# Value products of branch B four heads at a time, and a new sharing of the first sequence's preparation

### What does this kernel compute?

```python
x = L0_attn_x                                   # 32 sequences, 256 x 128
xn = layernorm(x)
out = x + attention_A(xn) + ffn_B(xn)

# A: 16 heads of 8, biases, causal softmax, output product
q, k, v = heads(xn @ Wq + bq), heads(xn @ Wk + bk), heads(xn @ Wv + bv)
A = softmax(mask(q @ k.T / 8**0.5)) @ v @ Wm + bm

# B: latent attention, 16 heads, one shared latent of 16 as key and value; then experts
def ffn_B(x):
    x = x + latent_attention(rmsnorm(x, w_ln1))
    return x + moe(rmsnorm(x, w_ln2))           # 8 experts, top 2, and a shared one
```

### Which lines change?

In branch B `pv_half` no longer does one product for each head and each of the 8 (128 queries wide); it does one for each four heads (512 wide), so two for each unit, into the column group `2a+qt`. It waits for each unit's exponential apart. `norm` transposes and reads the other layout. In the preamble five pieces of VectorE go to GpSimd (`gp_rope` twice, `gp_rlo`, `gp_kt`, `gp_ks`), and `identb`, `maskb` and the high part of `wvA` to ScalarE. GpSimd's clearing of `qsB[1]` (one instruction) becomes eight ScalarE copies of zeros in period -1. The DMA issues of the first `qsB` that were ScalarE's go to SyncE, which issues all six. `prep_a0` and `prep_a1` go from VectorE to ScalarE for sequences 1 to 3. In period -1 the joining of A's maxima and two of VectorE's preparations come behind the maxima of the slot instead of ahead of them, and sequence 0's units begin in `EX` rather than `MX`.

```diff
-        WQK, WIDB, WX, WKK, WN, WMASK, WV = range(1, 8)
+        WQK, WX, WKK, WN, WV = range(1, 6)
...
         def gp_rlo(e, w, b):
             w.wait_ge(s_pb1, b + 1)
+            released(w, "np", b)
...
-                w.wait_ge(s_mr, 12)
+                w.wait_ge(s_mr, 11)
         def max_bank(b, u):
-            return EX if b == 0 and u % 2 else MX
+            return MX if b or u % 2 else EX
...
-                w.wait_ge(s_wa, WMASK)
+                w.wait_ge(s_mk, 2)
...
             def pv_half(br, b, hh):
                 n = 4 * b + 2 * br + hh
-                w.wait_ge(s_pt, 3 * n + 3)
...
+                begun = set()
                 for u in range(3 * hh, 3 * hh + 3):
                     kt, qt, h0 = UNITS[u]
+                    P = PT[unit(br, b, u) % 4]
+                    w.wait_ge(s_pt, unit(br, b, u) + 1)
+                    if br == 1:
+                        for a in range(2):
+                            r = 32 * (2 * a + qt)
+                            t = mm(PV[r:r + 17, :], vB[b % 3][:, kt, :], P[:, a, :], qt not in begun, True)
+                        begun.add(qt)
+                        continue
                     for i in range(8):
                         a, j = divmod(i, 4)
-                        v = vA[b % 3][:, kt, h0 + i, :] if br == 0 else vB[b % 3][:, kt, :]
                         c = 256 * a + 128 * qt
-                        t = mm(PV[32 * j:32 * j + (9, 17)[br], c:c + 128], v,
-                               PT[unit(br, b, u) % 4][:, a, 128 * j:128 * j + 128], u == 3 * hh and a == 0, True)
+                        t = mm(PV[32 * j:32 * j + 9, c:c + 128], vA[b % 3][:, kt, h0 + i, :], P[:, a, 128 * j:128 * j + 128], u == 3 * hh and a == 0, True)
...
# TensorE, period -1
-                    if c < 0 and k == 6:
-                        join_max(0, n1)
                     if body:
                         exp_pair(br, c, u)
                     if n1 < NB:
                         max_pair(br, n1, u)
+                    if c < 0 and k == 6:
+                        join_max(0, n1)
...
# VectorE, preamble
             prep_rope(0, 0)
-            gp_rope(e, w, 0, 0)
             prep_rope(0, 1)
-            gp_rope(e, w, 0, 1)
             prep_blo(0)
-            gp_rlo(e, w, 0)
             max_unit(0, 0, 0)
             prep_kk(0)
-            gp_kt(e, w, 0)
             max_unit(0, 0, 1)
             prep_v(0)
-            gp_ks(e, w, 0)
...
# VectorE, periods
-                    if k == 4 and soon:
-                        prep_a1(n2)
...
-                        if soon:
+                        if soon and body:
                             prep_blo(n2)
...
-                        if soon:
+                        if soon and body:
                             prep_v(n2)
...
-                    if c < 0 and k == 6:
-                        max_row(0, n1)
                     if n1 < NB and (c >= 0 or k >= 2):
                         max_unit(br, n1, u)
+                    if c < 0 and k == 6:
+                        prep_v(n2)
+                        max_row(0, n1)
                     if c == -1 and k == 5:
+                        prep_blo(n2)
                         setup_row()
...
-                        if soon:
-                            prep_a0(n2)
...
# ScalarE
+            high(identb[:], ident, 1.0, s_mk)
...
+            high(wvA[:, 0], wv_in, 1.0, s_hi)
+            high(maskb[:], mask.rearrange("p (n k) -> p n k", n=2), 1.0, s_mk)
             prep_nope(0)
             prep_rot(0)
-            stack_b(e, w, 0, act_b, d_br[0])
...
+                    if k == 4 and soon:
+                        prep_a1(n2)
...
+                        w.wait_ge(s_wp, 1)
+                        w.wait_ge(s_qz, 1)
+                        for h in range(8):
+                            t = e.activation(qsB[1][:, h], ct2[:].bitcast(F32), ACT.Copy)
+                        t.then_inc(s_qz, 1)
...
                             prep_qk(n2)
+                            prep_a0(n2)
...
# GpSimd, preamble
             prep_n(1)
+            gp_rope(e, w, 0, 0)
+            gp_rope(e, w, 0, 1)
+            gp_rlo(e, w, 0)
+            gp_kt(e, w, 0)
+            gp_ks(e, w, 0)
             e.memset(ksA[1][:].bitcast(F32), TWO_ONES).then_inc(s_k1[1], 1)
             e.memset(qsA[1][:].bitcast(F32), 0.0).then_inc(s_k1[1], 1)
-            e.memset(qsB[1][:].bitcast(F32), 0.0).then_inc(s_qz, 1)
...
# SyncE
-            stack_b(e, w, 0, sync_b, d_br[0])
+            stack_b(e, w, 0, sync_b + act_b, d_br[0])
```

More of the change, by code:

```diff
@@ L185, in build @@
         s_half, s_ksi, s_wa, s_wb, s_sa = (sem(n) for n in ("s_half", "s_ksi", "s_wa", "s_wb", "s_sa"))
-        s_bv, s_qz = sem("s_bv"), sem("s_qz")
+        s_bv, s_qz, s_mk = sem("s_bv"), sem("s_qz"), sem("s_mk")
         s_v, s_g = sem("s_v"), sem("s_g")
@@ L476, in norm @@
                         c = 256 * qt + 128 * a
-                        t = e.transpose(bk[:, c:c + 128], OT[n % 2][:, 256 * a + 128 * qt:256 * a + 128 * qt + 128], ident)
+                        o = c if br else 256 * a + 128 * qt
+                        t = e.transpose(bk[:, c:c + 128], OT[n % 2][:, o:o + 128], ident)
                 t.then_inc(f, 1)
@@ L698, in setup_wvo @@
                 for g in range(4):
-                    t = mm(bk[:, 64 * g:64 * g + 64], raw3[:, g, :], raw2[:, g, :], g == 0, g == 3)
+                    hh, a = divmod(g, 2)
+                    o = bk[:, 128 * hh:128 * hh + 128].rearrange("p (j a r) -> p a j r", j=4, a=2)[:, a]
+                    t = mm(o, raw3[:, g, :], raw2[:, g, :].rearrange("p (j r) -> p j r", j=4), g == 0, g == 3)
                 t.then_inc(f, 1)
@@ L990, in norm @@
                 bk, f = arrived(w, "norm", br, b, hh)
-                v = bk[:].rearrange("p (q h r) -> p q h r", q=2, h=8)
+                v = bk[:].rearrange("p (h q r) -> p q h r" if br else "p (q h r) -> p q h r", q=2, h=8)
                 rd = rden[o][:].rearrange("p (q h) -> p q h", q=2)
@@ L1160, in setup_qk @@
                 low(wqk[:, 1], sqk, 1.0, wqk[:, 0], 1).then_inc(s_wa, 1)
-                e.tensor_copy(identb[:], ident).then_inc(s_wa, 1)
             def setup_stack():
@@ L1185, in setup_n @@
                 split(wqx[:, 0, 0:256], wqx[:, 1, 0:256], wn).then_inc(s_wa, 1)
-                e.tensor_copy(maskb[:], mask.rearrange("p (n k) -> p n k", n=2)).then_inc(s_wa, 1)
-                split(wvA[:, 0], wvA[:, 1], wv_in).then_inc(s_wa, 1)
+                low(wvA[:, 1], wv_in, 1.0, wvA[:, 0], 4).then_inc(s_wa, 1)
             def setup_values():
@@ L1197, in setup_experts @@
                 m, v = expert(i)
-                low(m[:, 1], v, w2, m[:, 0], 4 + i).then_inc(s_wb, 1)
+                low(m[:, 1], v, w2, m[:, 0], 5 + i).then_inc(s_wb, 1)
             def setup_row():
@@ L1349, in prep_qk, with prep_a0, prep_a1 @@
                 e.activation(fA[:, 1, :], bk[:, 256:512], ACT.Identity, bias=cols[:, 1:2]).then_inc(f, 1)
+            def prep_a0(b):
+                released(w, "qk", b)
+                if b >= 1:
+                    wait_a(w, b - 1)
+                e.activation(pA[:, 0], fA[:], ACT.Copy).then_inc(s_pa0, 1)
+            def prep_a1(b):
+                w.wait_ge(s_ra, b + 1)
+                e.activation(pA[:, 1], rA[:], ACT.Copy).then_inc(s_pa1, 1)
             def prep_nope(b):
```

### Where does the old version spend its time?

How to read it: one execution, slowest core, us unless ns; L and a number is a source line. 1 busy time by engine, 2 the same in 40 slices (tenths; PEclk the granted TensorE clock), 3 DMA queues, 4 the chain that set the end, 5 groups by cost and what they waited for, 6 DMA issues and landing times.

```text
span 211.0 us, 5460 instructions; the slowest of 8 cores (209.8 to 211.0 us)
## 1 busy us (share of the span) xinstructions
PE 178.4 (85%) x2264; PEld 137.7 (65%) x2264; DVE 153.3 (73%) x353; ACT 95.5 (45%) x159; POOL 77.3 (37%) x94
## 2 busy tenths in 40 slices
PE   0548397876797999899999979999998999988984
PEld 0447375643584766688776768667776867767974
DVE  6689899697986876887889787666694134566781
ACT  3131225002654355558346445853555776755330
POOL 8379608459261387027155200230020230015200
PEclk9999859699999999999999999999999999999999
DMA  5974792300592200940320192000000010000001
GB/s 115 293 217 90 182 252 63 87 3 3 120 189 79 74 4 3 225 86 4 101 53 3 32 224 52 3 4 2 3 0 5 6 28 3 0 3 0 0 28 50
DMA packets 18312, 14.19 MB, mean 67 GB/s; under 512 B 5984, under 2 KB 14624, under 8 KB 18288
## 3 DMA queue, kind: packets, MB, share of 16 engines
q1 hardware_dynamic: 17728, 12.80, 25.6%
q10 hardware_dynamic: 432, 0.79, 1.3%
q0 software_dynamic: 128, 0.26, 0.4%
HBM read 3.68 MB, written 0.52 MB: 20 GB/s over the span
## 4 chain that ended last, share of the span: by engine, by line
PE 56%; DVE 21%; ACT 8%; POOL 5%; issue 4%; DMA 3%; SPq 1%; DVEq 0%; ACTq 0%; POOLq 0%
PE ps L380 16%; PE psm L380 12%; PE pse L380 12%; PE psv L380 10%; DVE R L966 5%; ACT PT L1389 3%; DMA qsB<-pB 3%; PE ps L477 2%; SPq L330 1%; ACT OT L1400 1%; POOL tc_ L266 1%; PE ps L555 1%; POOL pB L271 1%; DVE rt L1054 1%; DVE tc_ L937 1%
## 5 line engine op out<-in xcount | busy, mean ns | idle before, releaser
L966 DVE TRANSPOSE_TENSOR_REDUCE R<-psm 128x32 f32<-128x1024 f32 x42 | 52.3, 1246 | 16.2 <-PE psm L380 15.9
L1389 ACT ACTIVATE PT<-pse 128x1024 f32<-128x1024 f32 x42 | 43.0, 1024 | 27.9 <-PE pse L380 27.9
L380 PE MATMUL psm<-qsB,ks 63*128 63x512 f32 (+1 forms) x144 | 23.0, 426 | 1.6 <-DVE R L966 1.6
L380 PE MATMUL pse<-qsB,ks 64*128 64x512 f32 (+1 forms) x144 | 23.2, 427 | 0.0
L349 POOL TENSOR_TENSOR hT<-th,cbs 128x512 f32<-128x512 f32 x6 | 7.7, 1281 | 33.2 <-ACT cbs L1449 29.0
L380 PE MATMUL pse<-identb,maskb 64*128 64x256 bf16 x128 | 12.8, 278 | 4.9 <-ACT PT L1389 2.5
L1400 ACT ACTIVATE OT<-psv 128x512 f32<-128x512 f32 x16 | 9.6, 597 | 16.0 <-PE psv L380 16.0
L380 PEld LDWEIGHTS psm<-qsB,ks 63*128 63x128 f32 (+1 forms) x144 | 12.3, 188 | 4.5 <-DVE R L966 2.5
L380 PE MATMUL ps<-xs,wqx 128*128 128x256 f32 x72 | 12.6, 321 | 2.8 <-DVE wqx L1155 2.8
L380 PE MATMUL psm<-identb,maskb 64*128 64x256 bf16 x128 | 12.7, 278 | 2.2 <-DVE R L966 2.0
L380 PEld LDWEIGHTS ps<-xs,wqx 128*128 128x128 f32 x72 | 10.6, 217 | 4.6 <-DVE xs L909 3.0
(11 more groups left out here) (257 smaller groups left out, 411.0 us busy)
## 6 DMA issues: line engine op xcount, KB each, us to landing
qsB<-pB SPq DMA_DIRECT2D x21, 256.0 KB, 5.2
qsA<-pA SPq DMA_DIRECT2D x22, 64.0 KB, 2.0
ksA<-pA SPq DMA_DIRECT2D x22, 64.0 KB, 2.0
qsB<-pB ACTq DMA_DIRECT2D x3, 256.0 KB, 4.2
tables<-in_tables SPq DMA_DIRECT2D x1, 640.0 KB, 9.7
hT<-in_folds SPq DMA_DIRECT2D x1, 576.0 KB, 8.0
xs<-in_x SPq DMA_DIRECT2D x2, 256.0 KB, 6.4
out<-zz SPq DMA_DIRECT2D x4, 128.0 KB, 1.8
```

The costliest lines, as they stand in the source:

```text
L380: return e.matmul(o, l, r, start=start, stop=stop, skip_group_check=True)
L966: e.tensor_reduce(red, max_bank(b, u)[:].rearrange("p i (c q) -> p (i c) q", q=32), AX.X, ALU.max, apply_transpose=True).then_inc(s_mr, 1)
L1389: e.activation(PT[g % 4], exp_bank(b, u)[:], ACT.Exp, scale=(8.0 ** -0.5, 0.125)[br]).then_inc(s_pt, 1)
```

### What were the times without the change?

| | before |
|---|---|
| time, median of 3 runs | 213.02 us (212.68 to 213.88) |
| the profiled execution's own time | 212.78 us |
| its span on the slowest core | 211.0 us |
| TensorE matmuls, busy | 178.4 us (85%), 2264 instructions |
| VectorE, busy | 153.3 us (73%) |
| ScalarE, busy | 95.5 us (45%) |
| GpSimd, busy | 77.3 us (37%) |
| chain that ended last | PE 56%, DVE 21%, ACT 8%, POOL 5%, issue 4%, DMA 3% |

### Did it help?

New time over old: 1.0088, so slower.

The change made the kernel slower: 214.93 us (median, 214.14 to 216.02) against 213.02 us, a ratio of 1.0088 with a 95% interval of 1.0051 to 1.0124.

A forecast was written before the change was run, and what follows sets the result against it. A latency chain (VectorE's preamble, sequence 1's preparation) bounds the kernel until about 65 us, then TensorE sets the end. 213.0 - 5.5 + 2.4 - 0.3 - 0.4 = 209.2 us, range 205.5 to 212.2.

The forecast's parts named there:

- The start: Latency chain until about 65 us: 5.5 us gained into the TensorE part, sequence 0's `qsB` landing near 34 us being hidden.
- The two terms of the start: Preamble pieces leaving VectorE, 4 us; in slot 6 the maximum not waiting for the join and `prep_v`, 1.5 us more.
- The value products: B's eight halves: time goes by the fullest column group, 0.3 us more each, 2.4 us lost, nearly all on the chain.
- At the last half: B's last half, 1.55 us before: first units' products may start before the last exponential ends, 0.3 us gained.
- VectorE, eased of the casts of `prep_a0` and `prep_a1`: VectorE, without `prep_a0` and `prep_a1`: 0.4 us gained.
- The way to the other side: B's 512-wide products run one after another, 3 us a half, losing 12 us: 219 us; slower by over 0.5% given 0.08.

### Why was the prediction wrong?

It forecast 209.2 us, a gain of 3.8 us; the kernel lost 1.9 us. The main cause of the slower time is the wide value products: made alone, they took 215.45 us against 213.17 us (ratio 1.0116), while the rest of the change without them took 212.72 us (0.9963). The forecast had the products' loss nearly right and failed on the gain that should have outweighed it. By the places in the traces (medians of the cores), the start gave 1.2 us, two casts on ScalarE took 0.4 us and the wide products 2.5 us, which makes 1.7 us lost; forecast were 5.5 and 0.4 us gained and 2.1 us lost.

- **The start: 5.5 us gained, because sequence 0's `qsB` lands near 34 us, its first reader came at 38 us, and so the landing hides.** This is the step that failed. ScalarE, which waits for the landing, went on at 35.5 to 37.4 us on the eight cores. GpSimd's low part ended at 25.1 to 25.6 us, six issues from one engine then took over 3 us, and the last transfer needed 6 to 8.7 us more. And the reader at 38 us was the reader of the old schedule: taking work off VectorE brought it forward as well. On the slowest core of the changed kernel TensorE waited 6.0 us for the landing, ScalarE 5.7 us and VectorE, behind ScalarE, 6.6 us. At the keys of sequence 1 the changed kernel was 1.4 us ahead, and the run without the wide products, whose landing came 1.0 us later with the same six issues, 0.4 us: so the size of what came was in part luck.
- **The two terms of the start: 4 us from VectorE's preamble, 1.5 us from the new order in period -1.** The first brought nothing: ScalarE's high part of sequence 1, which now waits for the landing, began at 35.90 us against 35.09 us (medians of the cores). The whole gain arose behind it, where the stretch to the keys' product took 5.7 us in place of 8.0, 2.2 us gained for 1.5 forecast. No run changes the order alone, so this reading of the traces is not tested.
- **The second user of the transfer was overlooked.** The transfer also locks the buffer it reads, which ScalarE wants to write for sequence 1. With a buffer of its own for sequence 0 and narrow products the kernel took 210.73 us, against 213.54 us for the kernel before measured beside it; the narrow products and the new start with one buffer had taken 212.72 us against 213.17 us. With three of the six issues on ScalarE, narrow products and the one buffer, it took 211.42 us against 213.17 us. The Trainium skill's page "DMA: Bandwidth & Descriptors", in "Issuing engines are not separate DMA queues", says that issuing from several engines saves only issue time, usually small beside the transfer. The run fits this mechanism; here the saved issue time stood on the path, and the median span of the cores over all runs was 1.3 us shorter. What else made the landing late is open: from 28 to 36 us the DMA engines of the changed kernel were busy all the time (a share of 0.86 to 1.16 on every core), other transfers than those of this `qsB` among their work, and no run takes those away.
- **The value products: 0.3 us more a half, eight halves, 2.4 us.** The mechanism was right: the time goes by the fullest column group. The size was a little small: 1.84 us against 1.43 us, 0.41 us a half. With 256-wide products spread evenly a half took 1.42 us and the kernel stayed at 213.0 us against 213.17 us, which shows that the imbalance costs and not the width. Six of the eight halves passed 0.4 us on to everything behind them; the one near 112 us fell in a stretch where TensorE was not last and passed on nothing. The Trainium skill's page "TensorE: Matmul & The Clock Gate", in "Part 3: Packing small matmuls — row/col tiling", says that outputs placed in different column groups let matmuls run at once, and gives 2.38 times for three of them; the traces agree that they overlap, with 24 products of two 274 ns records in 1.43 us.
- **At the last half the first units' products start before the last exponential ends: 0.3 us gained.** This came as forecast. The products began 0.25 us before the exponential ended, when TensorE was done with an expert's product, and ScalarE read them 1.71 us after its end, against 1.62 us before the change. So the last half cost 0.1 us and not 0.4.
- **VectorE, eased of the casts of `prep_a0` and `prep_a1`, gives 0.4 us.** It went the other way. ScalarE's casts stand between exponentials: from A's value product near 67 us to the one near 102 us it takes 34.79 us with the casts on ScalarE and 34.35 us with them on VectorE, both with narrow products, 0.44 us lost. ScalarE was busy for only 49% of the span of the changed kernel, and still the chain ran through it there.
- **The way to the other side** that was named, wide products one after another at 3 us a half, did not happen; a half took 1.84 us. The kernel was slower for a simpler reason: the expected cost met a gain that was not there.

### What carries over to other kernels?

When work leaves the engine that leads a chain, ask again for every transfer who reads it, and who wants to write its source buffer, at the new times and not at those of the old trace. Slack read from the old trace is spent by the gain itself. When matmuls share the array by column groups, count the columns of the fullest group. In this kernel 24, 12 or 6 products cost by that (1.43, 1.42 and 1.84 us for 768, 768 and 1,024 columns) and not by their number, so fewer and wider ones saved nothing and cost as soon as they didn't divide evenly. An engine with a low busy share can still be the worst place for an extra piece, if the piece falls between two links of the chain.

### What did the hardware show that I had not expected?

The landing of the same six transfers differed from run to run and from core to core without any change to them: in the full change seven cores could go on between 35.5 and 36.8 us and one at 37.45 us; in the run without the wide products, whose start differs only in the order of Wo, the median was 1.0 us later (36.88 against 35.90 us).

Moving work to GpSimd slowed a tiny piece of VectorE. From the timeline of the changed kernel on core 1:

```profile
27.14 0.72 POOL L290 TENSOR_TENSOR ks<-kt_,ks 128x256 fp32r<-128x256 f32 x1
27.20 0.69 DVE L876 COPY sm<-mv 128x2 f32<-128x2 f32 x1
```

and of the kernel before:

```profile
31.34 0.17 DVE L866 COPY sm<-mv 128x2 f32<-128x2 f32 x1
```

A copy of two elements for each partition lasted 0.69 us beside GpSimd's subtraction and 0.17 us without it, and ended with it. The Trainium skill's page "SBUF — State Buffer", in "Summary: rules for kernel authors", says that when VectorE is in a 2-port mode, or has two inputs in SBUF while GpSimd reads SBUF, the later of the two instructions is blocked until the first ends. This trace looks like it; which mode the copy ran in, it doesn't show. It cost nothing here, since VectorE had 5 us of idle time ahead.
